# A mixture-of-experts layer: every expert on every token, or tiles of tokens sorted by expert

**Profile.** How to read it: one execution, slowest core, us unless ns; L and a number is a source line. 1 busy time by engine, 2 the same in 40 slices (tenths; PEclk the granted TensorE clock), 3 DMA queues, 4 the chain that set the end, 5 groups by cost and what they waited for, 6 DMA issues and landing times.

```text
span 4644.0 us, 74313 instructions
## 1 busy us (share of the span) xinstructions
PE 4211.0 (91%) x29264; PEld 2808.9 (60%) x29264; DVE 3069.3 (66%) x8799; ACT 2654.6 (57%) x4335; POOL 197.5 (4%) x148
## 2 busy tenths in 40 slices
PE   2889999899999999999999999999999999999998
PEld 2456666556666655656666665555666666565567
DVE  4566777775666577777656667777666566777752
ACT  1346566555555566656555556565655556565664
POOL 0000000000000000000000000000000000000000
PEclk9689999999999999999999999999999999999999
DMA  2000000000000000000000000000000000000000
GB/s 76 1 1 1 1 1 1 1 5 6 1 6 6 1 1 1 1 1 5 6 6 1 6 1 1 1 1 3 3 6 6 3 1 1 1 1 1 3 3 5
DMA packets 24521, 20.60 MB, mean 4 GB/s; under 512 B 3176, under 2 KB 21616, under 8 KB 24048
## 3 DMA queue, kind: packets, MB, share of 16 engines
q1 hardware_dynamic: 24176, 15.85, 1.2%
HBM read 11.65 MB, written 4.19 MB: 3 GB/s over the span
## 4 chain that ended last, share of the span: by engine, by line
PE 69%; DVE 22%; ACT 6%; issue 2%; DMA 0%; DVEq 0%
PE bank L744 18%; PE bank L686 10%; PE bank L674 7%; DVE neg_max L1067 7%; PE bank L734 4%; PE bank L736 4%; PE bank L735 3%; PE bank L655 2%; PE bank L508 2%; ACT L830 2%; PE bank L503 2%; DVE x L1144 2%; PE bank L533 2%; PE bank L534 1%; PE bank L600 1%
## 5 line engine op out<-in xcount | busy, mean ns | idle before, releaser
L1067 DVE TENSOR_REDUCE neg_max<-bank 128x1 fp32r<-128x512 f32 x2048 | 1313.4, 683 | 773.9 <-PE bank L655 764.1
L810 ACT ACTIVATE probs<-bank 128x512 f32<-128x512 f32 x2048 | 1111.8, 598 | 1095.7 <-PE bank L674 1093.7
L744 PEld LDWEIGHTS bank<-w,hid 128*128 128x128 f32 x8192 | 1043.7, 199 | 500.2 <-issue 345.2
L744 PE MATMUL bank<-w,hid 128*128 128x128 f32 x8192 | 1208.2, 293 | 11.9 <-DVE x L1144 6.5
L830 ACT ACTIVATE hid<-bank,b 128x512 f32<-128x512 f32 x1024 | 681.7, 689 | 124.3 <-PE bank L736 116.7
L655 PE MATMUL bank<-Km,Qs 32*128 32x512 f32 x2048 | 618.3, 508 | 93.2 <-DVE neg_max L1067 71.6
L686 PE MATMUL bank<-probs,val 128*32 128x512 f32 x4096 | 606.1, 667 | 0.0
L674 PE MATMUL bank<-Qs,Km 32*128 32x512 f32 x2048 | 546.0, 504 | 13.7 <-ACT probs L810 11.7
L734 PE MATMUL bank<-t_hi,w_hi 128*128 128x512 f32 x1024 | 436.8, 427 | 59.5 <-ACT hid L830 59.5
L736 PE MATMUL bank<-t_hi,w_lo 128*128 128x512 f32 x1024 | 404.0, 395 | 0.0
L735 PE MATMUL bank<-t_lo,w_hi 128*128 128x512 f32 x1024 | 403.2, 394 | 0.0
(11 more groups left out here) (236 smaller groups left out, 4517.1 us busy)
## 6 DMA issues: line engine op xcount, KB each, us to landing
x<-in_x SPq DMA_DIRECT2D x16, 256.0 KB, 3.0
out<-x SPq DMA_DIRECT2D x16, 256.0 KB, 2.3
probs<-in_L_ffn_w SPq DMA_DIRECT2D x1, 2048.0 KB
hid<-in_c_spread SPq DMA_DIRECT2D x1, 1024.0 KB
qk_decay<-in_c_q_decay SPq DMA_DIRECT2D x1, 256.0 KB
qk_decay<-in_c_k_decay SPq DMA_DIRECT2D x1, 256.0 KB
z<-in_c_time SPq DMA_DIRECT2D x1, 256.0 KB
w_qkv<-in_L_ffn_w_qkv SPq DMA_DIRECT2D x1, 192.0 KB
```

What stands on the lines that cost most here:

```text
L744: last = pe.matmul(O[:, P * tt:P * (tt + 1)], hid[:, e % 2, c, P * tt:P * (tt + 1)], w2[:, e * HC + c, :], start=(c == 0), stop=(c == HC - 1))
L810: act.activation(probs[:, step % 2, g, :], filled("s", n, step, g)[:], ACT.Exp, scale=SCALE).then_inc(act_freed, 1)
L1067: dve.tensor_reduce(neg_max[:, t % 2, qt, col:col + 1], filled("max", n, t, qt, g)[:], AX_X, ALU.max, negate=True).then_inc(dve_freed, 1)
```

**Starting point.**

- median of three executions: 4629.75 us (4619.77 to 4643.41)
- the profiled execution, and its span: 4645.81 us, 4644.0 us
- Tensor (PE) busy: 4211.0 us, 91%
- Vector (DVE) busy: 3069.3 us, 66%
- Scalar (ACT) busy: 2654.6 us, 57%
- GpSimd (POOL) busy: 197.5 us, 4%
- chain that ended last: PE 69%, DVE 22%, ACT 6%, issue 2%
- DMA, mean over the span: 4 GB/s

**Reference program.**

```python
def moe_ff(x, w_gate, w1, b1, w2, b2):          # t: [tokens, 128], 8 experts, 512 hidden
    probs = softmax(t @ w_gate)
    tw, ti = top_k(probs, 2)
    tw = tw / sum(tw, axis=-1)
    for e in range(8):
        we = sum(where(ti == e, tw, 0.0), axis=-1)
        out = out + we[:, None] * (gelu(t @ w1[e] + b1[e]) @ w2[e] + b2[e])

x = x + retention(norm(x)); x = x + transformer(norm(x))
x = x + scan(norm(x));      x = x + transformer(norm(x))
```

**Modification.** Two runs share one pass of the experts. A matmul with a triangle of ones and matmuls with ones rank each token among those that chose the same expert; Vector turns the ranks into row numbers of 15 tiles of 256 rows, each tile of one expert. GpSimd scatters the normalized tokens (16 indirect transfers of 128 rows) into a buffer in device memory, and fetches the weights of each tile's expert with an indirect transfer into one of four slots. Per tile: two transposes, split in a high and a low part, hidden products of 256 columns, output products, a copy by Scalar, a store. Per run 8 indirect transfers gather the two rows of each token, and Vector adds them with their weights. The packed weights are written to device memory once at the start. The order of the runs' layers changes and x has 7 slots instead of 5; the table of times is as in the diff.

```diff
-SLOTS = 5
+SLOTS = 7
 STEPS = NG * TT
+TILE = 256
+TILES = 2 * T * 2 // TILE + NE - 1
+ROWS = TILES * TILE
+HALVES = TILE // P
+WROW = 3 * NHID + HC
+W_SLOTS = 4
+
+
...
+def burst(m, i):
+    return 2 * m + 2.5 + i / 4
+def when_experts(m):
+    b = 2 * m + 1
+    out = [(b + 1.215, ("k_rank", m))]
+    out += [(b + 1.25 + 0.004 * i, ("scatter", m, i)) for i in range(4 * TT)]
+    for s in range(TILES):
+        at, odd = burst(m, s // 2), s % 2
+        out.append((max(at - 0.23, b + 1.24) + 0.05 * odd, ("w_load", m, s)))
+        out.append((at - 0.14 + 0.01 * odd, ("x_load", m, s)))
+        out.append((at - 0.08 + 0.02 * odd, ("x_turn", m, s)))
+        for h in range(2):
+            out.append((at + BURST * (2 * odd + h + 0.25) / 4 / 4, ("hid", m, s, h)))
+            last = at + (BURST + (1 - BURST) * (2 * odd + h + 0.35) / 4) / 4
+            out.append((last, ("out", m, s, h)))
+        out.append((last + 0.02, ("y_store", m, s)))
+    for k in range(2):
+        out += [(b + 3.4 + 0.1 * k + 0.004 * i, ("y_get", 2 * m + k, i)) for i in range(2 * TT)]
+        out.append((b + 3.455 + 0.1 * k, ("combine", 2 * m + k)))
+    return out
...
+                sp.wait_ge(loaded, 16 * n_loads[0])
+                by_partition = all_w.rearrange("(e p) n -> p e n", p=P)
+                sp.wait_ge(split_done, 1)
+                load(by_partition[:, :, 0:NHID], w1_hi.bitcast(F32))
+                sp.wait_ge(split_done, 2)
+                load(by_partition[:, :, NHID:2 * NHID], w1_f)
+                for i in range(2):
+                    load(xs[i].rearrange("(p r) c -> p (r c)", p=P),
+                         arena[:].rearrange("p a t -> p (a t)")[:, 0:ROWS * C // P])
...
-            def hidden(r, e, c):
-                if e == 0 and c == 0:
-                    pe.wait_ge(g_lo, r + 1)
-                cols = slice(P * c, P * (c + 1))
-                dst = for_act("hid", r, e, c)
-                pe.matmul(dst[:], w1_hi[:, e, cols], t_hi[:], start=True, stop=False)
-                pe.matmul(dst[:], w1_hi[:, e, cols], t_lo[:], start=False, stop=False)
-                pe.matmul(dst[:], w1_lo[:, e, cols], t_hi[:], start=False, stop=True).then_inc(act_filled, 1)
-
-            def output(r, e, tt):
-                if tt == 0:
-                    pe.wait_ge(act_freed, act_ring.count("hid", r, e, HC - 1))
-                    if NE * r + e:
-                        pe.wait_ge(m_weighed, NE * r + e)
+            def k_rank(m):
+                pe.wait_ge(g_we, 2 * m + 2)
+                dst, last = for_dve("k_rank", m), 2 * TT
+                for j in range(last):
+                    pe.matmul(dst[:, NE * j:NE * (j + 1)], causal[:], mask[:, j, :],
+                              start=(j == 0), stop=False)
+                    for i in range(j + 1, last + 1):
+                        end = pe.matmul(dst[:, NE * i:NE * (i + 1)], ones[:], mask[:, j, :],
+                                        start=False, stop=(j == last - 1))
+                end.then_inc(dve_filled, 1)
+
+            def x_turn(m, s):
+                tile = TILES * m + s
+                pe.wait_ge(xg_in[tile % 2], 16 * (tile // 2 + 1))
+                dst = for_act("x_turn", m, s)
+                for h in range(HALVES):
+                    last = pe.transpose(dst[:, P * h:P * (h + 1)], xg[:, tile % 2, h, :], ident[:])
+                last.then_inc(act_filled, 1)
+
+            def hidden(m, s, half):
+                tile = TILES * m + s
+                if half == 0:
+                    pe.wait_ge(w_in[tile % W_SLOTS], 16 * (tile // W_SLOTS + 1))
+                    pe.wait_ge(x_lo, tile + 1)
+                dst = for_act("hid", m, s, half)
+                for i in range(2):
+                    at = P * (2 * half + i)
+                    hi, lo = (w_rows[:, tile % W_SLOTS, at + NHID * j:at + NHID * j + P] for j in range(2))
+                    cols = dst[:, TILE * i:TILE * (i + 1)]
+                    pe.matmul(cols, hi, t_hi[:, tile % 2, :], start=True, stop=False)
+                    pe.matmul(cols, hi, t_lo[:, tile % 2, :], start=False, stop=False)
+                    last = pe.matmul(cols, lo, t_hi[:, tile % 2, :], start=False, stop=True)
+                last.then_inc(act_filled, 1)
+
+            def output(m, s, h):
+                tile = TILES * m + s
+                if h == 0:
+                    pe.wait_ge(act_freed, act_ring.count("hid", m, s, 1))
+                    if tile:
+                        pe.wait_ge(y_kept, tile)
+                at = P * h
                 for c in range(HC):
-                    last = pe.matmul(O[:, P * tt:P * (tt + 1)], hid[:, e % 2, c, P * tt:P * (tt + 1)],
-                                     w2[:, e * HC + c, :], start=(c == 0), stop=(c == HC - 1))
-                if tt == TT - 1:
+                    w2 = w_rows[:, tile % W_SLOTS, 2 * NHID + P * c:2 * NHID + P * (c + 1)].bitcast(F32)
+                    last = pe.matmul(O[:, at:at + P], hid[:, tile % 2, c, P * h:P * (h + 1)], w2,
+                                     start=(c == 0), stop=(c == HC - 1))
+                if h == HALVES - 1:
                     last.then_inc(m_out, 1)
 
...
-            def hidden(r, e, c):
-                act.activation(hid[:, e % 2, c, :], filled("hid", r, e, c)[:], ACT.Gelu_apprx_tanh,
-                               bias=b1[:, e * HC + c:e * HC + c + 1]).then_inc(act_freed, 1)
+            def x_turn(m, s):
+                tile = TILES * m + s
+                src = filled("x_turn", m, s)[:, 0:TILE]
+                if tile >= 2:
+                    act.wait_ge(x_lo, tile - 1)
+                act.activation(tT_s[:, tile % 2, :], src, ACT.Identity,
+                               bias=ln_wb[:, 3:4], scale=ln_wb[:, 2:3]).then_inc(act_freed, 1)
+
+            def hidden(m, s, half):
+                tile = TILES * m + s
+                src = filled("hid", m, s, half)
+                if half == 0 and tile >= 2:
+                    act.wait_ge(m_out, tile - 1)
+                for i in range(2):
+                    c = 2 * half + i
+                    b1 = w_rows[:, tile % W_SLOTS, 3 * NHID + c:3 * NHID + c + 1].bitcast(F32)
+                    last = act.activation(hid[:, tile % 2, c, :], src[:, TILE * i:TILE * (i + 1)],
+                                          ACT.Gelu_apprx_tanh, bias=b1)
+                last.then_inc(act_freed, 1)
+
+            def output(m, s, h):
+                if h < HALVES - 1:
+                    return
+                tile = TILES * m + s
+                act.wait_ge(m_out, tile + 1)
+                if tile >= 2:
+                    act.wait_ge(y_out[tile % 2], 16 * (tile // 2))
+                act.copy(y_sb[:, tile % 2, :], O[:, 0:TILE]).then_inc(y_kept, 1)
 
...
-            def output(r, e, tt):
-                if tt < TT - 1:
-                    return
-                xs = x[:, slot_of(r)]
-                dve.wait_ge(m_out, NE * r + e + 1)
-                if e:
-                    dve.wait_ge(m_weighed, NE * r + e)
-                else:
-                    dve.wait_ge(dve_freed, dve_ring.count("g_bias", r))
-                for t in range(TT):
-                    last = dve.scalar_tensor_tensor(xs[:, t, :], O[:, P * t:P * (t + 1)], we[:, r % 2, t, e:e + 1],
-                                                    xs[:, t, :], ALU.mult, ALU.add)
-                last.then_inc(m_weighed, 1)
+            def k_rank(m):
+                src = filled("k_rank", m)
+                tiles, upto, first = k_small[:, 0, :], k_small[:, 1, :], k_small[:, 2, :]
+                link(dve.tensor_scalar(tiles, src[:, 2 * TT * NE:(2 * TT + 1) * NE], 1.0 / TILE, 0.5 - 0.5 / TILE,
+                                       ALU.mult, ALU.add))
+                link(dve.tensor_scalar(tiles, tiles, ROUND, None, ALU.add))
+                link(dve.tensor_scalar(tiles, tiles, -ROUND, None, ALU.add))
+                link(dve.tensor_tensor_scan(upto, ones[:, 0:NE], tiles, 0.0, ALU.mult, ALU.add))
+                link(dve.tensor_tensor(first, upto, tiles, ALU.subtract))
+                link(dve.tensor_scalar(first, first, float(TILE), -1.0, ALU.mult, ALU.add))
+                dve.tensor_tensor(k_row[:], src[:, 0:2 * TT * NE].rearrange("p (j e) -> p j e", e=NE),
+                                  first.unsqueeze(1).broadcast_to([P, 2 * TT, NE]), ALU.add).then_inc(dve_freed, 1)
+                dve.tensor_tensor(k_tile[:], upto.unsqueeze(1).broadcast_to([P, TILES, NE]),
+                                  tile_no[:, 1:].rearrange("p (s e) -> p s e", e=NE), ALU.is_le)
+                dve.wait_ge(dve_freed, dve_ring.count("k_rank", m))
+                link(dve.tensor_tensor(k_pick[:], hot[:], k_row[:].unsqueeze(1).broadcast_to([P, 2, 2 * TT, NE]),
+                                       ALU.mult))
+                dve.tensor_reduce(k_slot[:].rearrange("p k j -> p (k j)"),
+                                  k_pick[:].rearrange("p k j e -> p (k j) e"), AX_X, ALU.add)
```

(208 more changed lines are left out.)

37 lines of the change are left out of this document (16 added, 21 removed).

**Outcome.** New time over old: 1.082, so slower.

The changed kernel took 5011.8 us (5005.8 to 5020.9), the kernel before 4631.0 us beside it: a ratio of 1.082, 95% interval 1.079 to 1.086. It is slower by 381 us.

A forecast was written before the change was run, and what follows sets the result against it. Tensor was taken to bound the kernel: 4630 - 800 (work saved) + 100 (bubbles) + 65 (tail) + 50 (start) + 30 (transfer waits) = 4075 us, 8 in 10 between 3890 and 4400.

The forecast's parts named there:

- Tensor sets the pace, and the sorted tiles save it about 800 us: Mid-kernel: Tensor, busy 132 of 145 us, is the limit; 119 us per pair of runs become 68, over 16 pairs.
- Some 4 us of ranking matmuls: On Tensor, once per pair of runs: ranking adds some 4 us, counted with 15 tiles of 4.3 us in the 68.
- Bubbles of perhaps 100 us: Scalar's and Vector's work fills more of a shorter run, so bubbles grow and give back perhaps 100 us.
- GpSimd's transfers cost about 1.27 us each, with small waits, 30 us: 47 indirect transfers per pair fill 60 us of some 240 on GpSimd; small waits add about 30 us in all.
- A tail longer by 65 us, a start longer by 50: Last pair's ranking, scatter, tiles and gather stand almost alone, 65 us; packing weights and clearing buffers before the first run, 50.
- The fear of transfers of 4 us: Transfers hold GpSimd three times as long, Tensor waits 50 us per pair: about 4875 us; chance of slower overall 0.12.

**Why the prediction was wrong.**

The forecast was 4075 us, faster; the kernel took 5011.8 us against 4631.0. The main cause of the slowdown is two kinds of stop in every pair of runs, which the forecast priced at a few us. The ranking matmuls hold Tensor for 18.6 us on average, with the other engines idle, where 4 were allowed. Done with 9 matmuls in place of 44, the kernel took 4784.4 us, 227 less. And Vector, which executes its steps in order, waits for the gathered rows, 273 us in all; while it waits it takes no row maxima of the attention scores, so that Tensor finds no free bank. With the rows added later the kernel took 4824.6 us, 187 less. With both it took 4577.6 us: 434 us come back, more than the 381 lost, and the kernel is 1.2% faster than the one before (ratio 0.986 to 0.990).

- *Tensor sets the pace, and the sorted tiles save it about 800 us.* Right in kind, and the tile was priced well: eight instructions of an output take 1.16 us as before, and hidden matmuls of 256 columns start 0.12 us apart where 0.14 was assumed. Tensor's work at full clock fell from 4011 to 3401 us, and to 3300 us with the cheap ranking and the later addition, 711 us off. So some 90 us of the 800 did not come. And saved work is saved time only if Tensor stays busy at its clock.
- *Some 4 us of ranking matmuls.* This term failed. The forecast shows no working for it; it is 0.09 us for each of 44 matmuls. Its own row for an output had a nearer price: four matmuls there are eight instructions in 1.16 us, 0.29 us a matmul, which makes 12.8 us for 44. Each ranking is 88 loads of 128 columns and 88 matmuls. In the kernel before with the ranking added alone, they start 0.107 us apart at full clock, which would be 9.4 us for the 88, and 0.213 us at half clock, 18.7 us; in the sorted kernel 15 of 16 rankings had half clock from end to end and took 18.8 us (the last one 18.6). Added alone to the kernel before, the ranking cost 295 us, 18.5 us each: 13.7 to 16.4 us for the block itself, which began at full clock there, and the rest in the work after it, still at the low clock. The Trainium skill, in "TensorE: Matmul & The Clock Gate", section "LDWEIGHTS (loading the stationary operand)", says that a weight load costs by its columns and not by the contraction dimension; its formula gives an estimate of 107 ns for 128 columns. The 0.107 us measured at full clock agrees with that; at the low clock the trace has twice as much.
- *Bubbles of perhaps 100 us.* The term was mis-sized: idle time of Tensor rose by 540 us. The largest part by one releaser is the wait for Vector to take the row maxima, 301 us (72 before), which fell to 100 us when the gathered rows were added later. The rest is spread over the tail and short round trips to Scalar and Vector, which the expert products may have covered before; no run shows that they did.
- *No term for the clock.* What the low clock cost while Tensor was busy rose from 200 to 645 us; the mean clock fell from 0.95 to 0.83. This was left out of the sum, and it is the largest piece of the 937 us between forecast and measurement: 445 us of it, beside 295 us more idle time than the forecast's four terms allow (540 for 245) and 190 us less work saved (610 for 800). The same page of the Trainium skill, section "HAM oscillation — how this bites in real kernels", tells of Tensor falling back to the low clock after idle gaps. The trace agrees in part: in the stretch ahead of one ranking in mid-kernel, with Tensor busy 4.5 of 6 us, the clock was already down to 0.61. Gaps are not the whole of it. In the kernel before with the ranking added, the clock fell in the course of a ranking, without a gap. And with the 9 matmuls the low clock cost 141 us less while idle time rose by 17, but with the rows added later idle time fell by 185 us and the low clock cost only 28 us less.
- *GpSimd's transfers cost about 1.27 us each, with small waits, 30 us.* The first half was right: they start 1.25 us apart. The term for the waits failed: 273 us for 30. In mid-kernel the first eight gathers start at 2289.7 us, and Vector has its rows at 2301.6, but had come to their addition 7.1 us before; the second eight wait for that addition in turn. There were 32 such waits. The fear of transfers of 4 us, the forecast's way to a slower kernel, did not come true; the kernel was slower by another way.
- *A tail longer by 65 us, a start longer by 50.* From the last bias addition to the end it is 151 us against 62, 89 more; the first matmul starts at 77.4 us against 62.8, 15 more. Together 104 for 115, near only because one error offsets the other.

Even the kernel with both repairs missed the forecast by some 500 us. Against the kernel before it had 290 us more of the low clock (490 for 200), where the forecast had nothing; 358 us more of idle time (791 for 433), where the forecast allowed 245 in its four terms (100 for bubbles, 65 for the tail, 50 for the start, 30 for waits, all counted as idle time); and 711 us less work, where it had 800. What brings the low clock outside the rankings, and how much of it would go if the small gaps were closed, was not tried and stays open.

The new order of the layers is not part of it: alone, on the kernel before, it gave 4624.4 us, a ratio of 0.999.

**What to carry to other kernels.**

Price a matmul with few columns by its weight load and by both clock levels, and make many small ones into a few wide ones. When work is taken off the limiting engine, the gaps that it covered open, so look for each place where an engine waits in order for a new round trip through memory and move that step later. Split the span into work at full clock (busy time times granted clock), time lost to the low clock, and idle time; this shows which of them took the gain back.

**What the runs showed of the hardware.**

The Tensor clock fell to its lower level (0.50, 1.2 of 2.4 GHz) during an unbroken row of weight loads with matmuls of 8 columns: 0.98 on average over the first 5.4 us of the row, 0.50 over the other 8.7. It did so in all 16 rankings of the kernel before with the ranking added, whose mean clock was 0.93. A busy row in the profile is no sign of a full clock. And 63 GB/s of transfers, where there had been 4, did not slow Vector or Scalar: a row maximum took 684 ns against 683, an exponential 599 against 598.
